# The last unit's product and residual accumulated on TensorE, and the output stores divided between two queues

### What does this kernel compute?

```python
x = x + rnn(x, cond, Wx0, Wh0, b0)      # h = tanh(x_t Wx + h Wh + b), 32 steps
x = x + rnn(x, cond, Wx1, Wh1, b1)
# experts: H = 512, E = 4, each expert masked to some time steps
out = 0
for e in range(E):
    y = gelu(x @ ew1[e] + eb1[e]) @ ew2[e] + eb2[e]
    out = out + w_be[:, e][:, None, None] * mask[e][None, :, None] * y
x = x + out + (gelu(x @ sw1 + sb1) @ sw2 + sb2)
# modulated linear layer
ys = cond / sqrt(128)
d = rsqrt((ys * ys) @ (weight * weight) + 1e-8)
x = x + ((x * ys[:, None, :]) @ weight) * d[:, None, :]
```

### What does the change do?

For the last two tiles TensorE first turns `mix` without the last unit into the PSUM bank `hid_ps[1]`, by a product with the identity, and then adds the turned `last_wy`, a second buffer that GpSimd zeroes at the start. VectorE no longer adds the last unit into `mix`; it writes `last_wy_ys` in two pieces, one per tile, and then `last_wy`. In groups 0 and 1, SyncE's queue takes the first half of the tiles and ScalarE's the second. In the last group each tile's store is cut into two: time steps 0 and 1 of the tile (partitions 0 to 63) by SyncE, and time steps 2 and 3 by ScalarE.

```diff
@@ -108,6 +108,7 @@
         wy = sb("wy", [P, 2, H])
         LAST_TILE = GROUPS[-1][0]
         last_wy_ys = sb("last_wy_ys", [P, (TILES - LAST_TILE) * P])
+        last_wy = sb("last_wy", [P, (TILES - LAST_TILE) * P])
         w_ys = sb("w_ys", [P, B])
         xs = sb("xs", [P, N])
         o_sb = sb("o_sb", [P, TILES, D])
@@ -173,7 +174,6 @@
         z_ready, z_tanh, diag_ready, wbc_ps, w_ready = (sem(n) for n in ("z_ready", "z_tanh", "diag_ready", "wbc_ps", "w_ready"))
         mix_init, mix_step, xs_ready = sem("mix_init"), sem("mix_step"), sem("xs_ready")
         last_zero, w_ys_ready, last_wy_ready = sem("last_zero"), sem("w_ys_ready"), sem("last_wy_ready")
-        last_mix = sem("last_mix")
         tail_mix, tail_xs = sem("tail_mix"), sem("tail_xs")
         last_ps, last_mul, last_add, stored = sem("last_ps"), sem("last_mul"), sem("last_add"), sem("stored")
 
@@ -243,9 +243,14 @@
                 sp.dma_start(dn_raw[:, e, :, :], dn_src[e].rearrange("(j p) d -> p j d", p=P)).then_inc(dn_in[e], 16)
             for g, (k0, k1, _, _) in enumerate(GROUPS):
                 sp.wait_ge(last_add, g + 1)
-                for k in range(k0, k1 if g < len(GROUPS) - 1 else k0 + 1):
-                    sp.dma_start(out_tiles[:, :, k, :], o_sb[:, k, :]).then_inc(stored, 16)
-            sp.wait_ge(stored, 16 * TILES)
+                if g < len(GROUPS) - 1:
+                    for k in range(k0, (k0 + k1) // 2):
+                        sp.dma_start(out_tiles[:, :, k, :], o_sb[:, k, :]).then_inc(stored, 16)
+                else:
+                    for i, k in enumerate(range(k0, k1)):
+                        sp.wait_ge(last_add, g + 1 + i)
+                        sp.dma_start(out_tiles[0:TPT // 2, :, k, :], o_sb[0:P // 2, k, :]).then_inc(stored, 16)
+            sp.wait_ge(stored, 16 * (LAST_TILE + 2 * (TILES - LAST_TILE)))
 
 
         @blk.gpsimd
@@ -263,6 +268,7 @@
             nc.gpsimd.memset(ones[:], 1.0).then_inc(consts, 1)
             pool.wait_ge(consts, 4)
             nc.gpsimd.memset(last_wy_ys[:], 0.0).then_inc(last_zero, 1)
+            nc.gpsimd.memset(last_wy[:], 0.0).then_inc(last_zero, 1)
 
             pool.dma_start(w3_sb[:], w3).then_inc(w3_in, 16)
             pool.dma_start(timew_sb[:], time_w).then_inc(gate_in, 16)
@@ -363,9 +369,13 @@
                 if s == GATE_LOGITS + 3:
                     act.wait_ge(z_ready, 1)
                     nc.scalar.activation(gt[:, 4, :], gt[:, 3, :], ACT.Tanh, scale=0.125).then_inc(z_tanh, 1)
-            for i, k in enumerate(range(LAST_TILE + 1, TILES)):
-                act.wait_ge(last_add, len(GROUPS) + 1 + i)
-                act.dma_start(out_tiles[:, :, k, :], o_sb[:, k, :]).then_inc(stored, 16)
+            for g, (k0, k1, _, _) in enumerate(GROUPS[:-1]):
+                act.wait_ge(last_add, g + 1)
+                for k in range((k0 + k1) // 2, k1):
+                    act.dma_start(out_tiles[:, :, k, :], o_sb[:, k, :]).then_inc(stored, 16)
+            for i, k in enumerate(range(LAST_TILE, TILES)):
+                act.wait_ge(last_add, len(GROUPS) + i)
+                act.dma_start(out_tiles[TPT // 2:TPT, :, k, :], o_sb[P // 2:P, k, :]).then_inc(stored, 16)
 
         @blk.vector
         def _(dve):
@@ -504,17 +514,17 @@
                 bias = bias_col[:, (E + 1) * NB + e:(E + 1) * NB + e + 1]
                 dve.wait_ge(w_ready, 1)
                 if u == LAST:
-                    dve.wait_ge(last_zero, 1)
+                    dve.wait_ge(last_zero, 2)
                     dve.wait_ge(w_ys_ready, 1)
                     dve.wait_ge(down_done, (u + 1) * NB)
                     start = t0 * B - LAST_TILE * P
-                    cols = slice(t0 * B, t1 * B)
-                    for target, weight in ((last_wy_ys[:, start:start + n], w_ys[:]), (wy[:, i % 2, 0:n], w_bc[:, e, :])):
-                        nc.vector.scalar_tensor_tensor(target.rearrange("p (t b) -> p t b", b=B), y, bias,
-                                                       weight.rearrange("p (t b) -> p t b", t=1).broadcast_to([P, t1 - t0, B]),
+                    first = P - start
+                    for target, weight, c0, c1 in ((last_wy_ys, w_ys[:], 0, first), (last_wy_ys, w_ys[:], first, n),
+                                                   (last_wy, w_bc[:, e, :], 0, n)):
+                        nc.vector.scalar_tensor_tensor(target[:, start + c0:start + c1].rearrange("p (t b) -> p t b", b=B),
+                                                       y[:, c0 // B:c1 // B, :], bias,
+                                                       weight.rearrange("p (t b) -> p t b", t=1).broadcast_to([P, (c1 - c0) // B, B]),
                                                        ALU.add, ALU.mult).then_inc(last_wy_ready, 1)
-                    dve.wait_ge(last_wy_ready, 2)
-                    nc.vector.tensor_tensor(mix[:, cols], wy[:, i % 2, 0:n], mix[:, cols], ALU.add).then_inc(last_mix, 1)
                     return
                 if i >= 2:
                     dve.wait_ge(mix_step, 2 * len(early_units) + i - 1)
@@ -816,13 +826,19 @@
                 for k in range(LAST_TILE, TILES):
                     cols, o = slice(k * P, (k + 1) * P), slice((k - LAST_TILE) * D, (k - LAST_TILE + 1) * D)
                     nc.tensor.matmul(hid_ps[0][:, o], xs[:, cols], w3_sb[:], start=k == LAST_TILE, stop=False, skip_group_check=True)
-                pe.wait_ge(last_wy_ready, 1)
+                for k in range(LAST_TILE, TILES):
+                    cols, o = slice(k * P, (k + 1) * P), slice((k - LAST_TILE) * D, (k - LAST_TILE + 1) * D)
+                    nc.tensor.matmul(hid_ps[1][:, o], mix[:, cols], ident[:], start=k == LAST_TILE, stop=False, skip_group_check=True)
                 for k in range(TILES - LAST_TILE):
+                    pe.wait_ge(last_wy_ready, k + 1)
                     o = slice(k * P, (k + 1) * P)
                     last = nc.tensor.matmul(hid_ps[0][:, o], last_wy_ys[:, o], w3_sb[:], start=False, stop=True, skip_group_check=True)
                 last.then_inc(last_ps, 1)
-                pe.wait_ge(last_mix, 1)
-                residual(LAST_TILE, TILES, hid_ps[1])
+                pe.wait_ge(last_wy_ready, TILES - LAST_TILE + 1)
+                for k in range(TILES - LAST_TILE):
+                    o = slice(k * P, (k + 1) * P)
+                    last = nc.tensor.matmul(hid_ps[1][:, o], last_wy[:, o], ident[:], start=False, stop=True, skip_group_check=True)
+                last.then_inc(last_ps, 1)
 
             keep_warm(WARM_WAIT)
             for s in range(ALL_STEPS):
```

### What does the profiler show before the change?

One profiled execution on the slowest core, in us unless ns is written; L12 is line 12 of the kernel. 1 busy time (PEld: TensorE's weight loads), 2 busy tenths in 40 slices (PEclk: granted clock), 3 DMA queues, 4 the chain that ended last, 5 costly groups with the idle time before them and its releaser, 6 DMA issues.

```text
span 91.3 us, 1564 instructions
## 1 busy us (share of the span) xinstructions
PE 85.2 (93%) x497; PEld 70.6 (77%) x497; DVE 62.0 (68%) x163; ACT 58.8 (64%) x147; POOL 17.9 (20%) x31
## 2 busy tenths in 40 slices
PE   5999999999999999999999989999999999999900
PEld 1356889979999997898888766788888989999600
DVE  0022739977979799699996887683663848659820
ACT  0513456767677667565748999988988989933000
POOL 5870000000000000000000000099750313870000
PEclk9999999999999999999999999999999999999999
DMA  0584999600000000000000000000000000000221
GB/s 9 156 210 140 234 279 340 180 0 0 0 4 4 0 7 0 0 0 0 0 0 0 0 0 7 0 0 0 0 0 0 4 0 0 0 11 9 81 84 56
DMA packets 6246, 4.14 MB, mean 45 GB/s; under 512 B 515, under 2 KB 5566, under 8 KB 6238
## 3 DMA queue, kind: packets, MB, share of 16 engines
q1 hardware_dynamic: 5862, 3.82, 14.7%
q0 software_dynamic: 192, 0.14, 0.6%
q10 hardware_dynamic: 184, 0.08, 0.3%
HBM read 3.52 MB, written 0.52 MB: 44 GB/s over the span
## 4 chain that ended last, share of the span: by engine, by line
PE 74%; DVE 12%; issue 5%; ACT 3%; DVEq 0%
PE y_ps L668 8%; PE hid_ps L762 6%; PE y_ps L789 6%; PE y_ps L791 5%; PE rnn_ps L739 5%; PE y_ps L790 5%; PE rnn_ps L727 5%; PE hid_ps L763 5%; PE hid_ps L764 5%; PE y_ps L785 5%; PE hid_ps L760 5%; DVE hid_lo L490 4%; PE rnn_ps L716 3%; PE hid_ps L727 2%; DVE hid_hi L486 2%
## 5 line engine op out<-in xcount | busy, mean ns | idle before, releaser
L490 DVE TENSOR_TENSOR hid_lo<-hid_ps,hid_hi 128x512 fp32r<-128x512 f32 (+3 forms) x29 | 17.6, 607 | 9.7 <-ACT hid_hi L340 9.5
L335 ACT ACTIVATE hid_ps<-hid_ps,bias_col 128x512 f32<-128x512 f32 (+3 forms) x29 | 17.2, 594 | 2.5 <-PE hid_ps L764 1.1
L340 ACT ACTIVATE hid_hi<-hid_ps 128x512 fp32r<-128x512 f32 (+3 forms) x29 | 15.5, 533 | 0.9
L789 PE MATMUL y_ps<-hid_hi,dn_hi 128*128 128x512 f32 (+3 forms) x36 | 13.8, 382 | 0.2 <-DVE hid_lo L490 0.2
L762 PE MATMUL hid_ps<-x_hi,up_hi 128*128 128x512 f32 (+3 forms) x36 | 13.5, 375 | 0.0
L763 PE MATMUL hid_ps<-x_lo,up_hi 128*128 128x512 f32 (+3 forms) x36 | 12.9, 359 | 0.0
L764 PE MATMUL hid_ps<-x_hi,up_lo 128*128 128x512 f32 (+3 forms) x36 | 12.9, 359 | 0.0
L791 PE MATMUL y_ps<-hid_lo,dn_hi 128*128 128x512 f32 (+3 forms) x36 | 12.9, 359 | 0.0
L790 PE MATMUL y_ps<-hid_hi,dn_lo 128*128 128x512 f32 (+3 forms) x36 | 12.9, 359 | 0.0
L335 ACT ACTIVATE hid<-hid_ps,bias_col 128x128 f32<-128x128 f32 (+4 forms) x19 | 9.4, 496 | 4.7 <-PE hid_ps L760 2.9
L321 ACT ACTIVATE h<-rnn_ps,cond_col 128x32 f32<-128x32 f32 x24 | 6.8, 285 | 7.8 <-PE rnn_ps L727 7.8
(11 more groups left out here) (142 smaller groups left out, 146.2 us busy)
## 6 DMA issues: line engine op xcount, KB each, us to landing
up_raw<-in_L_cond_ew SPq DMA_DIRECT2D x4, 256.0 KB, 5.9
dn_raw<-in_L_cond_ew SPq DMA_DIRECT2D x4, 256.0 KB, 5.8
out<-o_sb SPq DMA_DIRECT2D x7, 64.0 KB
x_tok<-in_x SPq DMA_DIRECT2D x4, 96.0 KB, 2.9
up_raw<-in_L_cond_sw SPq DMA_DIRECT2D x1, 256.0 KB, 2.8
dn_raw<-in_L_cond_sw SPq DMA_DIRECT2D x1, 256.0 KB, 3.1
x_tok<-in_x SPq DMA_DIRECT2D x2, 64.0 KB
wh_sb<-in_L_cond_Wh SPq DMA_DIRECT2D x2, 64.0 KB, 3.0
```

Of the source, the lines that this page charges most:

```text
L335: nc.scalar.activation(gelu_out(k, n), hid_ps[k % HPS][:, 0:n], ACT.Gelu_apprx_tanh, bias=bias_col[:, e * NB + j:e * NB + j + 1]).then_inc ...
L340: nc.scalar.activation(hid_hi[:, k % HB, 0:n], gelu_out(k, n), ACT.Identity).then_inc(hid_top_act, 1)
L490: nc.vector.tensor_tensor(hid_lo[:, k % HB, 0:n], gelu_out(k, n), hid_hi[:, k % HB, 0:n].bitcast(f32), ALU.subtract).then_inc(hid_ready, 1)
L789: nc.tensor.matmul(o, dn_hi[:, e, j, :], h_hi, start=j == 0, stop=False)
```

### What were the times without the change?

| what | value |
|---|---|
| device time, three runs | 93.63, 93.94, 100.49 us |
| device time of the profiled execution | 93.24 us |
| span of the profiled execution | 91.3 us |
| TensorE busy | 85.2 us (93% of the span) |
| VectorE busy | 62.0 us (68%) |
| ScalarE busy | 58.8 us (64%) |
| GpSimd busy | 17.9 us (20%) |
| granted TensorE clock, mean | 0.998 of full speed |
| stores to `out` | 8, of 64.0 KB each |

### What was predicted before the run?

The drain of output packets through four DMA engines, not arithmetic, was taken to set the end. From 93.9 us, plus 1.6 for 66 more packets, less 0.1 to 0.2, it gave 95.3 us, range 94.1 to 96.2.

### Faster or slower?

New time over old: 1.0139, so slower.

The changed kernel takes 95.06 us (median of six runs) against 93.78 us for the kernel before (six runs). The ratio is 1.0139, with a 95% interval of 1.0090 to 1.0189: about 1.3 us slower, a difference clear of noise and under 2%. The profiled execution took 94.79 us. Here and in the experiments each median is over all runs of its kernel, disturbed ones of 100 to 108 us among them (11 of the 25 of the kernel before in most experiments), while the ratios leave those out.

A forecast was written before the change was run, and what follows sets the result against it.

The forecast's parts named there:

- The bound: End of the kernel: the drain of output packets through four DMA engines, at about 87 GB/s, sets the end, not arithmetic.
- The cause of the loss: Stores of the last two tiles: a half, two time steps outermost, uses two engines instead of four, the same for all halves.
- The size: Output drain: the two engines carry 330 packets instead of 264; 66 more at 24 ns each cost 1.6 us.
- The rebate for two engines alone: Drain of the halves: 0.1 to 0.2 us taken off if two engines alone take packets a little faster.
- The start of the product: TensorE's product after the last unit's weighting: starts perhaps 0.2 us earlier with a shorter first piece; the backlog swallows any win.
- The second zeroed buffer: Kernel start: zeroing one more buffer costs GpSimd about 0.3 us that nothing waits for.
- The way out to "not slower": Last stores: halves still spread over four engines, earlier last issue saves perhaps 0.2 us, giving 93.7 us; no separate chance given.
- What a second queue brings: Output stores: a second queue brings no bandwidth, since packets of both queues mixed ran at the same 87 GB/s.

### Why the prediction of 95.3 us came out right, and which steps of it missed

**The bound: held.** The prediction said that the end is set by the drain of the output's packets through four DMA engines and not by arithmetic. In the kernel before, stores move at about 87 GB/s from 84.2 to 90.5 us while the 16 engines are busy 29%, and VectorE is done at 87.46 us. Storing every group per time step, which spreads each store over 16 engines, took 92.15 us against 93.45 (ratio 0.9871) with nothing changed in the arithmetic of the changed kernel; part of that can be the quicker issue and start of such stores. With the new arithmetic alone, and the stores as before, the kernel took 93.46 against 93.64 us, no measurable difference.

**The cause of the loss: held.** The prediction said that a half tile, with two time steps outermost, is served by two engines, and by the same two for all halves. This is the main cause of the measured 1.3 us (95.06 against 93.78 us, ratio 1.0139). The trace of the changed kernel shows the traffic falling from 87 to 44 GB/s at 89.2 us and staying there for 3 us, with 44 packets in every half microsecond whether they come from one queue or from both. The halves put alone into the kernel before took 95.29 against 93.64 us (ratio 1.0178); the whole change with the last two tiles stored whole again took 93.57 against 93.64 us (ratio 0.9995). Each store closes with one small packet per engine that serves it, by the count: four for a whole tile (24 for six), two for a half (the other 8 of 32). The two engines were also among the four of the other stores: had they been others, the first halves would have run beside the backlog, but the 272 packets that passed after the drop hold all 264 of the halves. The number of stores isn't the cause, since with each half cut once more, into stores of one time step, the kernel took 93.37 against 93.64 us (ratio 0.9989). The Trainium skill, DMA: Bandwidth & Descriptors, "Why a DMA increments its semaphore by 16 and not by 1", states both parts: the slowest dimension that isn't 1 decides how many engines a DMA gets, and they are the lowest-numbered. The runs agree on the number for outermost sizes of 2, 4 and 32 (2, 4 and 16 closing packets a store); engine numbers aren't in these views.

**The size: held on the profile, a little less in the medians.** 66 more packets on the busiest engines at 24 ns each gave 1.6 us. The last packet now passes at 92.3 instead of 90.6 us; 0.1 us of that is a later start, and the span is 1.7 us longer. The ratio puts the loss at 1.3 us, with an interval of 0.8 to 1.8, and the forecast rise was 1.4. Part of that closeness is luck. The 24 ns came from the whole stretch, its ramp and dips included, where 23 ns on the plateau would have made 1.5 us; the rebate below took off what this had put on. The base of 93.9 us was a median of three runs, and six gave 93.78. With 1.5 us, no rebate and the base of 93.8 the sum is 95.3 us again.

**The rebate for two engines alone: missed.** The prediction took off 0.1 to 0.2 us in case two engines pass packets faster than four. They pass 44 packets in 0.5 us where four pass 87: 22.7 ns a packet on each against 23.0. Within a packet in the count the rate of an engine was the same with two as with four at work, so the term should have been zero.

**The start of the product: missed, at no cost.** The prediction let TensorE's product on the last unit start 0.2 us earlier, since its first piece is shorter. It started at 85.93 instead of 85.71 us, 0.1 us of which comes from the stage before it, which ended that much later in this execution. Both pieces were ready by 85.88, the first of them earlier, but in the changed program the products of `mix` with the identity stand ahead of this one, from 85.49 us on in the trace, and it followed them. From the last down-projection's end to VectorE's multiply it took 1.37 us instead of 1.35. The addition of 0.36 us that left VectorE had not been on the path: it ended at 86.37 us, and VectorE's next multiply began at 86.46, when TensorE's product was done.

**The second zeroed buffer: no cost, as said.** GpSimd is busy 0.2 us more (18.1 against 17.9 us) where 0.3 was estimated, and the run with the new arithmetic alone, which has this zeroing, lost nothing.

**The way out to "not slower": didn't happen.** The prediction's strongest case against itself was that the halves still spread over four engines, for 93.7 us. They closed with two small packets each and moved at 44 GB/s. What decided against it, reading the number of engines off the closing packets, is what the other runs bear out.

**What a second queue brings: as said, nothing.** With the first two groups divided between the queues and the last tiles whole, the ratio to the kernel before is 0.9995, and in the changed kernel the halves moved at 43 to 45 GB/s with both queues at work. The Trainium skill, DMA: Bandwidth & Descriptors, "Issuing engines are not separate DMA queues", says that DMAs started from different engines run on the same 16 DMA engines and interleave there. These numbers agree.

### What carries over to other kernels?

Before dividing a store, look at what it will have as its outermost dimension: a cut of [4, 32, 128] into two of [2, 32, 128] halved the engines, while a cut into pieces of [32, 128] took it to 16, with more stores and no loss. The rows were of 512 bytes throughout. The sign in a profile is traffic on a plateau (87 GB/s here) while the engines are busy a small fixed share (29%); the count of small packets per DMA said how many engines take part. When a plateau of that kind outlasts the arithmetic by 3 us, expect little from a small saving in the arithmetic behind the first stores; no run here had one, so that is argued and not shown. Arithmetic ahead of the first stores is another matter, since it sets when the traffic begins.

### What did the runs show of the hardware that wasn't expected?

Stores on 16 engines were quicker to issue and to start. No issue took over 0.463 us, those of 64 KB and 128 rows among them, where the stores on four engines took 0.537 us or more, and even the halves, with 64 rows on two engines, 0.528 us or more. From the first issue to the first packets it took about 0.85 us (82.95 to 83.80) instead of 1.2 us (82.90 to 84.10 before). Why isn't shown by these runs.

In the run with the last two tiles stored per time step, the last packet passed at 89.4 us, 1.2 us sooner than in the kernel before (0.5 us of this because the whole execution was earlier: its first store was issued at 82.4 us instead of 82.9). Yet SyncE waited until 90.5 us (its last issue ended at 88.6, and it waited 1.9 us more), and the kernel was no faster than the kernel before (ratio 0.9989). In the kernel before, the wait ends 0.4 us after the last packets, and with every store per time step about as long after them. What held the end back there stays open: no run was made for it.
